# Scattered rows, the last tile's adds and the row load of a ViT layer's expert kernel, each placed anew in the engines' written-out order

## The chip, the cores and the metric

The kernel runs as one program on one core of a Trainium2 chip. The metric is device time in microseconds, the median of three runs. One further execution was profiled; all rows below are of that one.

## The reference

The reference takes 64 images of 12 channels and 224x224 pixels through one layer of a vision transformer, in float32.

```python
pooled = x.reshape(64, 12, 14, 16, 14, 16).sum(axis=(3, 5))       # 196 tokens an image
h = einsum('bcij,ce->bije', pooled, cw).reshape(64, 196, 192)
# attention, 12 heads of 16: the softmax is replaced by 1 + qk + qk^2/2, relu, divided by its sum
h = h + attn(layernorm(h)) @ w_proj + b_proj
# experts: 8, two for each token by a softmax over router logits, their weights renormalised
z = layernorm(h)
for e in range(8):
    out += w_e * (gelu(z @ w1[e] + b1[e]) @ w2[e] + b2[e])        # 192 -> 768 -> 192
h = h + out
```

## The kernel before

**Steps.** The images are taken in 16 steps of four. A step pools its images (28 sums on VectorE, the name `P` in the lists below, line 1057, from 14 chunks of `x` that the queue of SyncE loads, line 467), makes the tokens' features, the attention and the router (`S1` to `S11`, `T`, `R`, `V`), and at its end scatters each token twice into a table in memory, `rows_d`, which has a list for each expert. The scatter is `Q0` to `Q3` on GpSimd: each issues four indirect DMAs (line 611), 16 a step. `P(s, p)` on VectorE pools for step `s + 1`; `P` on SyncE waits at every second one until that sum is done and then loads a further chunk (line 502).

**Tiles.** From step 4 on, the table is worked off beside the steps, three tiles of 512 rows a step, 48 tiles in all and nine half tiles at the end. VectorE picks the expert that has most rows left (`L`, line 1262, which writes `seli`). SyncE loads the 512 rows into `xr` (line 515) and the expert's `w1` (line 524), both for the tile after next, each into one of three buffers. TensorE transposes the rows (`X0`, `X1`, line 791), multiplies by `w1` in six chunks (`M0` to `M5`, line 951) and by `w2` in six (`N0` to `N5`, line 982). ScalarE has the GELU (line 716), casts (`W`, `X`) and the scaling of the result by its gate (`Y`, line 749). VectorE subtracts (`X`, `Z`) and keeps the tokens' numbers (`I`, line 1324, tile `ridx`). GpSimd adds the 512 results to the output, by four indirect DMAs a tile (`A`, line 622).

**Order.** No scheduler decides anything: `ORDER` names, for the three tiles of a step, all stages in a fixed order, and `tiles_do` walks it once for each engine, calling those stages for which that engine has a handler. So every engine executes its share of one common list in order, and waits on semaphores between engines. A name with `<` belongs to the tile before the one whose list it stands in. The first list belongs to the first tile of a step (its `M0` and `M1` stand at the end of the step before, in the fourth list), the fourth holds what is left of a step's third tile. `STEP_ALONE` is the order of the first three steps, `LAST` that of the fourth, `TAIL_ORDER` that of the tiles after the last step.

**The row load.** In SyncE's `load_rows`, a load for the lists up to `listed` steps waits for the pick, for the buffer (`s_xt`, `s_idx`), for all scatters of the steps before (`d_scat`) and for their residual output (`d_h1`). In the first tile of a step it is the first that needs the scatter of the step just ended. It is called by `L` on SyncE, and `J` (load of `w1`) follows it in the same queue, then the `P` of the chunk loads.

**The adds.** `A(j)` waits until the adds of tile `j - 1` have landed (`d_add`), tells the others so (`s_free`), then waits for the scaled results and issues its four adds. `Y(j)` and `I(j)` wait for `s_free`.

Of the kernel before, what the change touches and what calls it, by code (L numbers as in the profile page):

```python
# [36 lines left out]
B, C, IMG, PATCH = 64, 12, 224, 16  # L37
# [26 lines left out]
MC = FF // 128  # L64
# [47 lines left out]
def constants():  # L112
# [15 lines left out]
    for i in range(U):  # L128
# [30 lines left out]
STEP_ALONE = """S3 P P P P P P P P P P P P P P P P S4 S5 P P S6.0 S6.1 P S6.2 P S6.3 S7.0 P P S7.1 P P S8.0 P S8.1 P S8.2 P P S8.3  # L159
    T1 S10 T2 R V.0 V.1 S11 V.2 V.3 S9 Q0 Q1 Q2 Q3""".split()  # L160
ORDER = [
    """S1 M2 S2 P P L J P N0 N1 N2 X0 M3 W0 X1 S3 N3 P Z0 P P S4 P I M4 M5 W1 P P Z1 P P P Y N4 S5 N5""".split(),
    """M0 M1 M2 X0 S6.0 P S6.1 N0 N1 S6.2 P M3 X1 N2 P N3 W0 P S6.3 S7.0 <A S7.1 Z0 P P S8.0 L M4 M5 J S8.1 P P W1 P Z1 P""".split(),
    """M0 S8.2 S8.3 S10 R <A P <N4 <N5 <Y M1 M2 <I W0 V.0 S11 N0 P X0 Z0 M3 V.1 N1 V.2 N2 P X1 S9 V.3 W1 M4 Q0 Q1 Q2
       I P L Q3 Z1 P P M5""".split(),
    """M0 <A <Y <N3 <N4 <N5 <J M1""".split(),
]
LAST = """S3 P P P P P P P P P P S4 S5 P P P G0 S6.0 S6.1 S6.2 S6.3 S7.0 P S7.1 P G4 P P S8.0 S8.1 S8.2 S8.3 S10
    R V.0 V.1 V.2 P V.3 P P P S11 P G2 G1 S9 Q0 P Q1 Q2 Q3 P G3 P P P P""".split()
TAIL_ORDER = [  # L170
    """N0 M2 X0 W0 Z0 M3 X1 L J N1 M4 M5 W1 Z1""".split(),
    """M0 M1 <N2 <Y M2 <N3 <N4 <N5 <I N0 N1 X0 M3 L X1 N2 J M4 I W0 Z0 W1 Z1 M5 <A N3 N4 N5""".split(),
    """M0 <Y <A M1 M2 X0 W0 Z0 N0 M3 X1 N1 M4 M5 N2 L J A N3 N4 I W1 Z1 N5 Y""".split(),
    """M0 M1""".split(),
]
PARTS = CHUNKS * HALVES
# [4 lines left out]
def vit_layer(nc, x, cw, w_qkv, w_proj, b_proj, router, w1, b1, w2, b2, consts, padids, out):  # L181
# [3 lines left out]
    with ExitStack() as ctx:  # L185
# [3 lines left out]
        def sem(name):  # L189
            return ctx.enter_context(nc.semaphore(name))  # L190
# [132 lines left out]
        def given(engine, name, ins):  # L323

            ins.then_inc(s_set[engine], 1)

        def set_wait(eng, engine, name):
            eng.wait_ge(s_set[engine], SETUP[engine].index(name) + 1)
# [9 lines left out]
        s_gts, s_phTs = sem("moments_copied"), sem("phiT_copied")  # L338
        s_gw, s_gws = sem("gw_ready"), sem("gw_copied")
        s_u, s_us = sem("u_ready"), sem("u_copied")  # L340
        s_num, s_att = sem("num_ready"), sem("att_ready")
        s_turn, s_tA, s_tB = sem("att_turned"), sem("attT_by_act"), sem("attT_by_dve")
# [4 lines left out]
        s_pick = sem("tile_picked")  # L347
# [4 lines left out]
        s_h, s_hT = sem("hidden_ready"), sem("hidden_gelu")  # L352
# [13 lines left out]

        in_tail = [False]
        at_end = [False]
        rank_bank = [2]

        def groups(j):

            if isinstance(j, int):
                return TP if j < MIDDLE else TU
            return TU if in_tail[0] else TP
# [7 lines left out]
        def adds_before(j):  # L383
            if groups(j) == TP:
                return j * (16 * TP) + 16 * TP
            return (j - MIDDLE) * (16 * TU) + 16 * TP * (MIDDLE + 1)
# [15 lines left out]
        def tiles_do(eng, handlers, s=None, i=None, with_tiles=True, with_step=True, pooling=True, last=False):  # L402

            part = 0
            rank_bank[0] = 2 if with_tiles or last else 6
            lists = [LAST if last else STEP_ALONE]
            if with_tiles:
                lists = TAIL_ORDER if at_end[0] else ORDER
            for b, names in enumerate(lists):
                for name in names:  # L410
                    before = name[0] == "<"
                    if name[before] in "LJKMWZXNYAI":
                        if with_tiles and name[before] in handlers:
                            now[:] = [i, b - before]
                            handlers[name[before]](i * TILES_PER_STEP + b - before, (b - before) % 3,
                                                   *([int(name[before + 1:])] if name[before + 1:] else []))
                    elif name[0] == "P":
                        if with_step and pooling and "P" in handlers:
                            handlers["P"](s, part)
                        part += 1  # L420
                    elif with_step:
                        stage, quarter = (name.split(".") + [""])[0:2] if name[0] != "Q" else ("Q", name[1:])
                        if stage in handlers:
                            handlers[stage](s, *([int(quarter)] if quarter else []))
# [29 lines left out]
        def wait_first(eng, signal, value):  # L454

            eng.wait_ge(signal, value)
            eng.sem_inc(s_waits, 1)
# [5 lines left out]
        def _(sp):  # L463
# [52 lines left out]
                             .rearrange("(p n) c -> p n c", n=g)).then_inc(d_rows[buf], 16)  # L516

            def load_w1(j, buf, first=False):
                e = sp.value_load(seli[0:1, buf, 0:1], min_val=0, max_val=NE - 1)
                if not first:  # L520
                    wait_first(sp, s_w1l, 2 * j - 3)
                    wait_first(sp, s_hT, j * MC - 2 * MC + 2)
                for q, landed in enumerate((d_w1[buf], d_late[buf])):
                    sp.dma_start(w1r[:, buf, q].rearrange("p a f -> p (a f)"),
                                 w1[bass.ds(e, 1), :, q * 2 * HF:(q + 1) * 2 * HF]
                                 .rearrange("b p f -> p (b f)")).then_inc(landed, 16)
                sp.dma_start(b1s[:, buf], b1[bass.ds(e, 1)]
                             .rearrange("b p m -> p (b m)")).then_inc(d_late[buf], 16)
                sp.dma_start(b2t[0:3, buf], b2_d[bass.ds(e, 1)]
                             .rearrange("b k c -> k (b c)")).then_inc(d_late[buf], 16)  # L530
# [1 line left out]
            listed = [None]  # L532
            steps_left = [True]

            def L(j, b):
                load_rows(j + 2, (b + 2) % 3, listed[0])

            def J(j, b):
# [13 lines left out]
                    load_rows(j, j, PRO - 1, first=True)  # L552
                    load_w1(j, j, first=True)

            handlers = {"P": P, "L": L, "J": J, "S10": S10, "G4": G4}
            for s in range(PRO):
                tiles_do(sp, handlers, s=s, with_tiles=False, last=s == PRO - 1)
            with sp.Fori(PRO, STEPS - 2) as s:
# [30 lines left out]
        @block.gpsimd  # L589
        def _(pool):  # L590
            pool.sem_inc(s_free, 2)
            given("pool", "zeros", nc.gpsimd.memset(pad[:], 0.0))
            nc.gpsimd.memset(phi[:, :, 0:1], 1.0)
            nc.gpsimd.memset(att[:, :, ATT - 1:ATT], 1.0)
            nc.gpsimd.memset(mask[:], 0.0)
            nc.gpsimd.memset(ones[:], 1.0)
            nc.gpsimd.memset(cwT[:, :, 0:1], 0.0)
            nc.gpsimd.memset(b2t[:], 0.0)
            given("pool", "fills", nc.gpsimd.memset(rstd1[:], 1.0))
            pool.wait_ge(d_w, 16 * 7)  # L600
            set_wait(pool, "pool", "zeros")
            given("pool", "pad", nc.gpsimd.tensor_copy(pad[:, :, ROW - 1:ROW].bitcast(I32), padi[:].unsqueeze(2)))

            def Q(s, q):

                if q == 0:
                    wait_first(pool, s_norm, s * 4 + 4)
                    wait_first(pool, s_slots, s + 1)
                for t in (2 * q, 2 * q + 1):
                    for k in range(2):  # L610
                        pool.indirect_dma_start(  # L611
                            rows_d, bass.IndirectOffsetOnAxis(ap=sloti[:, k * NT + t:k * NT + t + 1], axis=0),
                            rows[:, t, :], None).then_inc(d_scat, 16)

            def A(j, b):
                g = groups(j)
                pool.wait_ge(d_add, adds_before(j))
                pool.sem_inc(s_free, 1)
                pool.wait_ge(s_idx, j + 1)
                wait_first(pool, s_ys, j * TP + 2 * TP)  # L620
                for n in range(g):
                    pool.indirect_dma_start(  # L622
                        out, bass.IndirectOffsetOnAxis(ap=ridx[:, b, n:n + 1], axis=0),
                        ys[:, b, n, :], None, compute_op=ALU.add).then_inc(d_add, 16)

            def Z(j, b, q):
                if at_end[0] or b in LOW_BY_DVE:
                    return
                nb = (b + 1) % 3
                cols = slice(q * FF // 2, (q + 1) * FF // 2)  # L630
                if q == 0 and b - 1 in LOW_BY_DVE:
                    pool.wait_ge(s_w1l, j * 2 + 2)
                pool.wait_ge(s_w1h, j * 2 + 3 + q)
                nc.gpsimd.tensor_tensor(w1l[:, :, cols], w1r[:, nb, q], w1h[:, :, cols].bitcast(F32),  # L634
                                        ALU.subtract).then_inc(s_w1l, 1)

            def G0(s):
                wait_first(pool, d_pad, 32)
                for n in range(TP):
                    pool.indirect_dma_start(  # L640
                        out, bass.IndirectOffsetOnAxis(ap=padi[:, n:n + 1], axis=0),
                        pad[:, n, 0:E], None, compute_op=ALU.add).then_inc(d_add, 16)

            def G1(s):
                Z(-1, -1, 0)
                Z(-1, -1, 1)

            schedule(pool, {"Q": Q, "A": A, "Z": Z, "G0": G0, "G1": G1})


        @block.scalar
# [757 lines left out]
```

## Time and profile before

| | |
|---|---|
| median of three runs | 1332.27 us (1332.2 to 1333.57) |
| the profiled execution | 1336.65 us, of which its span is 1334.7 us |
| TensorE matmul busy | 1217.7 us, 91% of the span |
| VectorE busy | 952.5 us, 71% |
| ScalarE busy | 596.2 us, 45% |
| GpSimd busy | 596.9 us, 45% |
| mean granted TensorE clock | 0.951 of full speed |
| the 16 DMA engines | 213 GB/s over the span |

Busy time counts the union of an engine's instructions. In a timeline a row has start, duration, engine, line, operation, tiles and count, and in brackets the idle time of the engine before it with what ended it; an engine with "q" is its sequencer, which also issues DMAs. A row with a count merges instructions that follow each other. Times in the program's columns are from the start of the span.

### The profile page before, as it was taken

The numbers are of one execution on the slowest core, as the hardware profiler recorded it, in microseconds if no ns is written. First come the engines' busy times: TensorE is split into PE (matmuls) and PEld (weight loads), VectorE is DVE, ScalarE is ACT, GpSimd is POOL, SyncE is SP. The second block draws the span as 40 slices with busy tenths as digits, with TensorE's granted clock in tenths as the row PEclk, the third lists the DMA queues.
The fourth block names the chain that finished last, engine by engine and source line by source line (L and its number), as shares of the span: only waits on it lengthen the run. The fifth ranks groups of instructions, "written<-read, shape, count | busy, mean of one in ns | idle before, by whom it ended". The sixth has DMA issues, their size and how long they took to land.

```text
span 1334.7 us, 26707 instructions
## 1 busy us (share of the span) xinstructions
PE 1217.7 (91%) x7299; PEld 1079.3 (81%) x7299; DVE 952.5 (71%) x3405; ACT 596.2 (45%) x1127; POOL 596.9 (45%) x485
## 2 busy tenths in 40 slices
PE   4767666999999999999999999999999899999886
PEld 3766555888888888888888888888889789889875
DVE  6799988787878787878787978797946333333453
ACT  0212223454545454545454545454545444445554
POOL 0004425526454646454546454546473643333422
PEclk9986566999999999999999999999999999999998
DMA  8688878687878787878787878888554854454544
GB/s 302 256 281 307 302 282 280 216 259 234 255 242 246 244 245 240 245 244 244 242 249 245 241 244 245 244 246 247 123 124 87 223 111 94 99 106 90 119 113 107
DMA packets 126504, 284.41 MB, mean 213 GB/s; under 512 B 24773, under 2 KB 70454, under 8 KB 126454
## 3 DMA queue, kind: packets, MB, share of 16 engines
q1 hardware_dynamic: 83350, 242.56, 54.0%
q0 software_dynamic: 43104, 41.25, 18.7%
q8 instruction: 23, 0.38, 0.1%
q14 instruction: 27, 0.22, 0.1%
HBM read 228.79 MB, written 54.95 MB: 213 GB/s over the span
## 4 chain that ended last, share of the span: by engine, by line
PE 52%; DVE 33%; issue 7%; DMA 3%; SPq 2%; ACT 1%; DVEq 0%; POOLq 0%; ACTq 0%; POOL 0%
PE ps L982 20%; PE ps L951 16%; DVE red L1057 12%; PE ps L791 5%; PE ps L898 3%; DVE stats L1185 2%; DVE w1l L1317 2%; PE ps L887 2%; PE ps L877 2%; PE ps L865 1%; PE ps L855 1%; DVE topi L1194 1%; DMA w1r<-L_ffn_w 1%; PE ps L980 1%; PE ps L922 1%
## 5 line engine op out<-in xcount | busy, mean ns | idle before, releaser
L622 POOL DMA_INDIRECT result<-ys,ridx x210 | 331.3, 1578 | 445.2 <-ACT ys L749 267.9
L982 PE MATMUL ps<-w2a,hid 128*128 x2520 | 451.3, 327 | 1.8 <-ACT hid L716 1.8
L982 PEld LDWEIGHTS ps<-w2a,hid 128*128 128x128 f32 x2520 | 413.6, 190 | 12.6 <-issue 2.6
L611 POOL DMA_INDIRECT rows_d<-rows,sloti x256 | 253.6, 991 | 258.8 <-issue 205.4
L1057 DVE TENSOR_REDUCE red<-xbuf 128x21 f32<-128x672 f32 x448 | 358.8, 840 | 8.1 <-DMA xbuf<-x 7.0
L716 ACT ACTIVATE hid<-ps,b1s 128x512 f32<-128x512 f32 (+1 forms) x344 | 222.9, 654 | 270.8 <-PE ps L951 214.6
L951 PE MATMUL ps<-xh,w1h 128*128 128x512 f32 (+1 forms) x344 | 155.6, 452 | 20.6 <-POOL w1l L634 9.3
L1294 DVE TENSOR_TENSOR xl<-ps,xh 128x512 fp32r<-128x512 f32 (+1 forms) x58 | 37.0, 638 | 174.1 <-ACT xh L735 174.1
L1317 DVE TENSOR_TENSOR w1l<-w1r,w1h 128x768 fp32r<-128x768 f32 x114 | 108.1, 953 | 46.5 <-ACT w1h L728 46.3
L951 PE MATMUL ps<-xb,w1h 128*128 128x512 f32 (+1 forms) x344 | 130.4, 379 | 0.0
L951 PE MATMUL ps<-xh,w1l 128*128 128x512 f32 (+1 forms) x344 | 130.2, 379 | 0.0
L951 PE MATMUL ps<-xb,w1l 128*128 128x512 f32 (+1 forms) x344 | 130.2, 378 | 0.0
L951 PE MATMUL ps<-xl,w1h 128*128 128x512 f32 (+1 forms) x344 | 130.1, 378 | 0.0
L749 ACT ACTIVATE ys<-ps,gate 128x192 f32<-128x192 f32 x210 | 71.5, 422 | 76.7 <-PE ps L982 76.7
L728 ACT CAST w1h<-w1r 128x768 fp32r<-128x768 f32 x116 | 95.5, 830 | 13.6 <-DMA w1r<-L_ffn_w 6.9
L951 PEld LDWEIGHTS ps<-xh,w1h 128*128 128x128 f32 x344 | 65.2, 190 | 38.5 <-issue 12.6
L791 PE MATMUL ps<-cst,xr 128*128 128x128 f32 (+1 forms) x428 | 66.1, 273 | 13.5 <-DMA xr<-rows_d 6.7
L951 PEld LDWEIGHTS ps<-xb,w1l 128*128 128x128 f32 x344 | 65.2, 190 | 13.0
L951 PEld LDWEIGHTS ps<-xb,w1h 128*128 128x128 f32 x344 | 65.3, 190 | 12.9
L951 PEld LDWEIGHTS ps<-xh,w1l 128*128 128x128 f32 x344 | 65.1, 189 | 12.7
L791 PEld LDWEIGHTS ps<-cst,xr 128*128 128x128 f32 (+1 forms) x428 | 53.0, 141 | 23.6 <-DMA xr<-rows_d 6.9
L951 PEld LDWEIGHTS ps<-xl,w1h 128*128 128x128 f32 x344 | 65.6, 191 | 4.8
(165 smaller groups left out, 1582.4 us busy)
## 6 DMA issues: line engine op xcount, KB each, us to landing
xbuf<-x SPq DMA_DIRECT2D x224, 672.0 KB, 6.6
w1r<-L_ffn_w SPq DMA_DIRECT2D x118, 384.0 KB, 5.1
xr<-rows_d SPq DMA_DIRECT2D x48, 402.0 KB, 3.4
result<-h1s SPq DMA_DIRECT2D x32, 294.0 KB
w2a<-L_ffn_w SPq DMA_DIRECT2D x8, 576.0 KB, 7.6
rows_d<-rows,sloti POOLq DMA_INDIRECT x256
rows_d<-pad SPq DMA_DIRECT2D x9, 402.0 KB, 6.0
result<-ys,ridx POOLq DMA_INDIRECT x210, 5.0
```

Of the source, the lines that this page charges most:

```text
L611: pool.indirect_dma_start(rows_d, bass.IndirectOffsetOnAxis(ap=sloti[:, k * NT + t:k * NT + t + 1], axis=0), rows[:, t, :], None).then_inc ...
L622: pool.indirect_dma_start(out, bass.IndirectOffsetOnAxis(ap=ridx[:, b, n:n + 1], axis=0), ys[:, b, n, :], None, compute_op=ALU.add).then_i ...
L716: nc.scalar.activation(hid[:, m % 3, 0:128 * g], ps[:, bank(b, f"M{m}"), 0:128 * g], ACT.Gelu, bias=b1s[:, b, m:m + 1]).then_inc(s_hT, 1)
L728: copy(w1h[:, :, cols], w1r[:, nb, q]).then_inc(s_w1h, 1)
L749: nc.scalar.activation(ys[:, b, i, :], yout(g, b, i), ACT.Copy, scale=gate[:, b, i:i + 1]).then_inc(s_ys, TP // g)
L791: return nc.tensor.transpose(dst, src, ident[0:n, 0:n])
L898: last = mm(ps[0:TOK, NUMB[q], (t % 2) * NV:(t % 2 + 1) * NV], phiT[:, t * TOK:(t + 1) * TOK], us[:, :, t % IPS, :], start=True, stop=True)
L951: last = mm(ps[:, bank(b, f"M{m}"), 0:128 * g], w, r, start=i == 0, stop=i == len(parts) - 1)
L982: last = mm(yout(g, b, n), hid[:, m % 3, cols], w, start=False, stop=m == MC - 1 and n % 2 == 1)
L1057: V.tensor_reduce(red[:, p * SUMS:(p + 1) * SUMS], xbuf[:, k % XSLOTS, h], AX.X, ALU.add).then_inc(s_pooled, 1)
L1294: V.tensor_tensor(xl[:, nb, 0:128 * g], ps[:, bank(b, "X0"), 0:128 * g], xh[:, nb, 0:128 * g].bitcast(F32), ALU.subtract).then_inc(s_xd, 1)
L1317: V.tensor_tensor(w1l[:, :, cols], w1r[:, nb, q], w1h[:, :, cols].bitcast(F32), ALU.subtract).then_inc(s_w1l, 1)
```

## The change

`load_rows` leaves `L` on SyncE and gets a name of its own, `B`. In the first list `B` stands after the twelfth `P`, far behind `L` and `J`; everywhere else it stands at or right after `L`. `load_w1` gets a wait for the pick. `I` in the first list goes from before `M4` to before `B`. On GpSimd, `A` is split into `F` (wait for the landed adds, `s_free`) and `A`; in the first lists of the steady state the pair for a step's third tile goes to after `H5`, where `H` with a number waits until TensorE has done that chunk of the tile (`s_h`). `H6`, `H8` and `H9` stand between the scatter groups `Q0` to `Q3` and wait for `M0`, `M2` and `M3` of the next step's first tile; in the first three steps the groups wait instead for copies of the next step. `H` does nothing after the last step.

```diff
--- before.py
+++ after.py
@@ -159,18 +159,18 @@
 STEP_ALONE = """S3 P P P P P P P P P P P P P P P P S4 S5 P P S6.0 S6.1 P S6.2 P S6.3 S7.0 P P S7.1 P P S8.0 P S8.1 P S8.2 P P S8.3
     T1 S10 T2 R V.0 V.1 S11 V.2 V.3 S9 Q0 Q1 Q2 Q3""".split()
 ORDER = [
-    """S1 M2 S2 P P L J P N0 N1 N2 X0 M3 W0 X1 S3 N3 P Z0 P P S4 P I M4 M5 W1 P P Z1 P P P Y N4 S5 N5""".split(),
-    """M0 M1 M2 X0 S6.0 P S6.1 N0 N1 S6.2 P M3 X1 N2 P N3 W0 P S6.3 S7.0 <A S7.1 Z0 P P S8.0 L M4 M5 J S8.1 P P W1 P Z1 P""".split(),
-    """M0 S8.2 S8.3 S10 R <A P <N4 <N5 <Y M1 M2 <I W0 V.0 S11 N0 P X0 Z0 M3 V.1 N1 V.2 N2 P X1 S9 V.3 W1 M4 Q0 Q1 Q2
-       I P L Q3 Z1 P P M5""".split(),
-    """M0 <A <Y <N3 <N4 <N5 <J M1""".split(),
+    """S1 M2 S2 P P L J P N0 N1 N2 X0 M3 W0 X1 S3 N3 P Z0 P P S4 P M4 M5 W1 P P Z1 P P P I B Y N4 S5 N5""".split(),
+    """M0 M1 M2 X0 S6.0 P S6.1 N0 N1 S6.2 P M3 X1 N2 P N3 W0 P S6.3 S7.0 <F <A S7.1 Z0 P P S8.0 L B M4 M5 J S8.1 P P W1 P Z1 P""".split(),
+    """M0 S8.2 S8.3 S10 R <F <A P <N4 <N5 <Y M1 M2 <I W0 V.0 S11 N0 P X0 Z0 M3 V.1 N1 V.2 N2 P X1 S9 V.3 W1 M4 Q0 H6 Q1 H8 Q2
+       I P L B H9 Q3 Z1 P P M5""".split(),
+    """M0 <Y <N3 <N4 <N5 <J M1 H5 <F <A""".split(),
 ]
 LAST = """S3 P P P P P P P P P P S4 S5 P P P G0 S6.0 S6.1 S6.2 S6.3 S7.0 P S7.1 P G4 P P S8.0 S8.1 S8.2 S8.3 S10
     R V.0 V.1 V.2 P V.3 P P P S11 P G2 G1 S9 Q0 P Q1 Q2 Q3 P G3 P P P P""".split()
 TAIL_ORDER = [
-    """N0 M2 X0 W0 Z0 M3 X1 L J N1 M4 M5 W1 Z1""".split(),
-    """M0 M1 <N2 <Y M2 <N3 <N4 <N5 <I N0 N1 X0 M3 L X1 N2 J M4 I W0 Z0 W1 Z1 M5 <A N3 N4 N5""".split(),
-    """M0 <Y <A M1 M2 X0 W0 Z0 N0 M3 X1 N1 M4 M5 N2 L J A N3 N4 I W1 Z1 N5 Y""".split(),
+    """N0 M2 X0 W0 Z0 M3 X1 L B J N1 M4 M5 W1 Z1""".split(),
+    """M0 M1 <N2 <Y M2 <N3 <N4 <N5 <I N0 N1 X0 M3 L B X1 N2 J M4 I W0 Z0 W1 Z1 M5 <F <A N3 N4 N5""".split(),
+    """M0 <Y <F <A M1 M2 X0 W0 Z0 N0 M3 X1 N1 M4 M5 N2 L B J F A N3 N4 I W1 Z1 N5 Y""".split(),
     """M0 M1""".split(),
 ]
 PARTS = CHUNKS * HALVES
@@ -366,7 +366,7 @@
 
         in_tail = [False]
         at_end = [False]
-        rank_bank = [2]
+        rank_bank, lone = [2], [False]
 
         def groups(j):
 
@@ -402,14 +402,15 @@
         def tiles_do(eng, handlers, s=None, i=None, with_tiles=True, with_step=True, pooling=True, last=False):
 
             part = 0
-            rank_bank[0] = 2 if with_tiles or last else 6
+            lone[0] = not with_tiles and not last
+            rank_bank[0] = 6 if lone[0] else 2
             lists = [LAST if last else STEP_ALONE]
             if with_tiles:
                 lists = TAIL_ORDER if at_end[0] else ORDER
             for b, names in enumerate(lists):
                 for name in names:
                     before = name[0] == "<"
-                    if name[before] in "LJKMWZXNYAI":
+                    if name[before] in "LBJHFMWZXNYAI":
                         if with_tiles and name[before] in handlers:
                             now[:] = [i, b - before]
                             handlers[name[before]](i * TILES_PER_STEP + b - before, (b - before) % 3,
@@ -516,6 +517,7 @@
                              .rearrange("(p n) c -> p n c", n=g)).then_inc(d_rows[buf], 16)
 
             def load_w1(j, buf, first=False):
+                wait_first(sp, s_pick, j + 1)
                 e = sp.value_load(seli[0:1, buf, 0:1], min_val=0, max_val=NE - 1)
                 if not first:
                     wait_first(sp, s_w1l, 2 * j - 3)
@@ -532,7 +534,7 @@
             listed = [None]
             steps_left = [True]
 
-            def L(j, b):
+            def B(j, b):
                 load_rows(j + 2, (b + 2) % 3, listed[0])
 
             def J(j, b):
@@ -552,7 +554,7 @@
                     load_rows(j, j, PRO - 1, first=True)
                     load_w1(j, j, first=True)
 
-            handlers = {"P": P, "L": L, "J": J, "S10": S10, "G4": G4}
+            handlers = {"P": P, "B": B, "J": J, "S10": S10, "G4": G4}
             for s in range(PRO):
                 tiles_do(sp, handlers, s=s, with_tiles=False, last=s == PRO - 1)
             with sp.Fori(PRO, STEPS - 2) as s:
@@ -606,22 +608,33 @@
                 if q == 0:
                     wait_first(pool, s_norm, s * 4 + 4)
                     wait_first(pool, s_slots, s + 1)
+                elif lone[0]:
+                    wait_first(pool, (s_gts, s_us, s_tA)[q - 1], (s + 2, s + 2, s * 2 + 3)[q - 1])
                 for t in (2 * q, 2 * q + 1):
                     for k in range(2):
                         pool.indirect_dma_start(
                             rows_d, bass.IndirectOffsetOnAxis(ap=sloti[:, k * NT + t:k * NT + t + 1], axis=0),
                             rows[:, t, :], None).then_inc(d_scat, 16)
 
-            def A(j, b):
-                g = groups(j)
+            def F(j, b):
+
                 pool.wait_ge(d_add, adds_before(j))
                 pool.sem_inc(s_free, 1)
+
+            def A(j, b):
+
+                g = groups(j)
                 pool.wait_ge(s_idx, j + 1)
                 wait_first(pool, s_ys, j * TP + 2 * TP)
                 for n in range(g):
                     pool.indirect_dma_start(
                         out, bass.IndirectOffsetOnAxis(ap=ridx[:, b, n:n + 1], axis=0),
                         ys[:, b, n, :], None, compute_op=ALU.add).then_inc(d_add, 16)
+
+            def H(j, b, m):
+
+                if not at_end[0]:
+                    wait_first(pool, s_h, j * MC + m + 1)
 
             def Z(j, b, q):
                 if at_end[0] or b in LOW_BY_DVE:
@@ -645,7 +658,7 @@
                 Z(-1, -1, 0)
                 Z(-1, -1, 1)
 
-            schedule(pool, {"Q": Q, "A": A, "Z": Z, "G0": G0, "G1": G1})
+            schedule(pool, {"Q": Q, "H": H, "F": F, "A": A, "Z": Z, "G0": G0, "G1": G1})
 
 
         @block.scalar
```

## Rows read from the trace of the kernel before

**Rows 1.** The page: its first line.
```profile
span 1334.7 us, 26707 instructions
```

**Rows 2.** Windows: stretch, length, busy PE PEld DVE ACT POOL, PEclk, DMA share, GB/s.
```profile
435.36:502.10 66.74, 65.84 (x406) 58.64 (x406) 55.50 (x197) 33.52 (x63) 34.64 (x29) 1.00 0.83 244
460.00:470.00 10.00, 10.00 (x62) 9.46 (x61) 7.14 (x14) 3.08 (x5) 3.01 (x2) 1.00 1.04 378
90.19:131.83 41.64, 28.46 (x141) 24.43 (x141) 38.83 (x133) 9.43 (x20) 15.50 (x16) 0.59 0.84 301
1060.00:1110.00 50.00, 48.82 (x268) 43.42 (x267) 16.67 (x63) 23.77 (x43) 21.25 (x14) 1.00 0.50 107
```

**Rows 3.** Waits of PE from 368 to 1030 us: total, times, longest.
```profile
PE ps L855 <- DVE red L1057: 3.5, 10, 0.4
```

**Rows 4.** Timeline of PE, one step: S1, M3, the end of M5, X0.
```profile
435.36 1.28 PE L855 MATMUL ps<-mixg,red 128*98 128x96 f32 x12 [0.36 <-DVE red L1057]
...
442.27 0.48 PE L951 MATMUL ps<-xh,w1h 128*128 128x512 f32 x1
...
451.32 0.40 PE L951 MATMUL ps<-xb,w1l 128*128 128x512 f32 x1
...
459.62 0.60 PE L791 MATMUL ps<-cst,xr 128*128 128x128 f32 x4
```

**Rows 5.** Timeline of DVE in the same step.
```profile
436.68 0.26 DVE L1140 COPY att<-ps 98x96 f32<-98x96 f32 x1 [1.29 <-PE ps L855]
...
441.57 1.60 DVE L1057 TENSOR_REDUCE red<-xbuf 128x21 f32<-128x672 f32 x2
...
454.48 2.36 DVE L1057 TENSOR_REDUCE red<-xbuf 128x21 f32<-128x672 f32 x3
461.01 0.69 DVE L1294 TENSOR_TENSOR xl<-ps,xh 128x512 fp32r<-128x512 f32 x1 [4.17 <-ACT xh L735]
...
478.02 0.13 DVE L1285 CAST seli<-pick 1x1 int32<-1x1 f32 x1
```

**Rows 6.** Timeline of SyncE's queue in the same step.
```profile
443.38 0.34 SPq L467 DMA_DIRECT2D xbuf<-x  x1
452.81 0.33 SPq L515 DMA_DIRECT2D xr<-rows_d  x1
...
479.43 0.33 SPq L515 DMA_DIRECT2D xr<-rows_d  x1
```

**Rows 7.** Waits of SyncE's queue, whole span: total, times, longest.
```profile
SPq L457 <- DMA rows_d<-rows,sloti: 78.1, 13, 8.5
```

**Rows 8.** Chunk loads issued at 475.21, 467.09 and 435.48: KB, us to landing.
```profile
xbuf<-x SPq DMA_DIRECT2D x1, 672.0 KB, 4.1
...
xbuf<-x SPq DMA_DIRECT2D x1, 672.0 KB, 5.1
...
xbuf<-x SPq DMA_DIRECT2D x1, 672.0 KB, 6.0
```

**Rows 9.** Row loads (tile xr) from 435 to 975 us, 24 of them.
```profile
DMA to landing us min/median/max: 3.1/3.4/3.8
```

**Rows 10.** Timeline of SyncE's queue and of PE, after the last step.
```profile
1055.01 0.35 SPq L515 DMA_DIRECT2D xr<-rows_d  x1
...
1059.13 0.66 PE L791 MATMUL ps<-cst,xr 128*128 128x128 f32 x4 [2.65 <-DMA xr<-rows_d]
```

**Rows 11.** Timeline of POOL: first scatter of a step, first add behind the 16.
```profile
430.47 1.00 POOL L611 DMA_INDIRECT rows_d<-rows,sloti  x1 [4.83 <-DVE sloti L1243]
...
451.36 1.62 POOL L622 DMA_INDIRECT result<-ys,ridx  x1 [0.30 <-issue]
```

**Rows 12.** Timelines of POOL and ACT in the fourth step.
```profile
205.46 0.95 POOL L611 DMA_INDIRECT rows_d<-rows,sloti  x1 [0.30 <-issue]
...
206.29 0.48 ACT L686 COPY attA<-ps 103x392 f32<-103x392 f32 x1 [7.02 <-PE ps L791]
...
225.57 0.56 ACT L735 CAST xh<-ps 128x512 fp32r<-128x512 f32 x1
```

More of the change, by code:

```diff
@@ L613, in Q @@
                             rows[:, t, :], None).then_inc(d_scat, 16)
+            def F(j, b):
+                pool.wait_ge(d_add, adds_before(j))
+                pool.sem_inc(s_free, 1)
             def A(j, b):
                 g = groups(j)
-                pool.wait_ge(d_add, adds_before(j))
-                pool.sem_inc(s_free, 1)
                 pool.wait_ge(s_idx, j + 1)
```

## The prediction

> **What bounds the kernel now.** I read the page first (shares of the engines), then the busy time by windows, then the waits of TensorE, and only then timelines of one step. From step 4 to step 15 the kernel is bound by TensorE: a step takes 66.74 us, and TensorE computes in 65.84 of them, at a granted clock of 1.00 [rows 2]. The reader is to see there that 0.90 us of idle time a step is all that the steady state can give back. The waits say what this idle time is: ten waits for VectorE's last pooling sum, none over 0.4 us, and no wait for a DMA between 368 and 1030 us [rows 3] (every line of that view names VectorE). So a transfer that TensorE needs is in time today, and a change can cost much more here than it can bring: TensorE has no slack to hide a stall in.
>
> Then I laid the timelines of TensorE, VectorE and SyncE's queue of one step over each other, from its `S1` at 435.36. Two chains run side by side from there. TensorE goes through its list and reaches `X0` of the second list, the transposes of the step's third tile, at 459.62 [rows 4]. VectorE starts at 436.68, as soon as `S1` is done, works without a wait that I can see until the twelfth pooling sum ends at 454.48 + 2.36 = 456.84, and only then stands idle for 4.17 us, waiting for the copy of those same transposes [rows 5]. It is a full engine up to that sum, not an idle one. The rows of that third tile are loaded at 452.81 today [rows 6], and a row load lands 3.1 to 3.8 us after its issue [rows 9], so by 456.6 at the latest: some 3 us ahead of `X0`.
>
> **The change, part by part.**
>
> *The row load of the first list, from `L` to `B`.* It was held up at `L` by the scatter: SyncE's queue waited 78.1 us in all at 13 such places [rows 7]. That wait goes away from in front of `J` and the chunk loads. But `B` stands behind the twelfth `P`, and `P` on SyncE waits until VectorE has done that sum. The new time of issue is therefore counted from VectorE's 456.84:
> - SyncE starts a chunk load 0.21 us after the sum it waits for (441.57 + 1.60 = 443.17 to 443.38) [rows 5, 6]: 457.05.
> - This issue takes 0.34 [rows 6]: 457.39.
> - The path through `load_rows`, from a pick that it had waited for (478.02 + 0.13) to the issue at 479.43, takes 1.28 [rows 5, 6]: 458.67, against 452.81 today, 5.9 us later and 0.95 us ahead of the transposes.
>
> Landing is bounded from both sides. Alone, at the shortest of [rows 9], 3.1 us: 461.77. Now however a chunk of 672 KB is issued 1.6 us ahead in the same queue, which the load of today doesn't have. A chunk lands after 4.1 us, 5.1 or 6.0 [rows 8]; the middle of the first two, 4.6, gives 461.65, and the 402 KB behind it take 1.09 us at the 378 GB/s that the engines moved when they were full [rows 2]: 462.74. With the 6.0 it is 464.14. So the stall at `X0`, counted from 459.62 [rows 4], is 2.2 us at least, 3.1 as I take it, and 4.5 at most. I take the middle because the chunk ahead is certain, while the 6.0 comes from a load at 435.48 [rows 8], amid a burst of scatters [rows 11], and there is none at 457.
>
> That a late row load stops TensorE, and at which distance, is shown once in the trace: after the last step a load issued at 1055.01 made the transposes wait 2.65 us, and they began 4.12 us after the issue [rows 10]. From 458.67 that distance would give 462.79, the same as my middle.
>
> How often: in steps 4 to 14, which load chunks; in step 15 no chunk is loaded any more, and `B` waits for the scatter as `L` does now. That is 11 times, and nothing takes it back, since both chains begin anew at the next `S1` and TensorE has but 0.90 us of idle time a step. 11 x 3.1 = 34 us; the bounds are 11 x 2.2 = 24 and 11 x 4.5 = 50.
>
> The Trainium skill has a price for one DMA (DMA: Bandwidth & Descriptors, "Anatomy of one DMA"): about 2.0 us and the bytes over 436 GB/s, so as an estimate from that page 2.9 us for 402 KB, a stall of 2.0 us and 22 us in all. The trace's 3.1 to 3.8 [rows 9] are above it and decide. The same page ("Queues, rings and completion order") says that one engine consumes its descriptors in ring order, which speaks for the chunk being ahead of the rows; that no row here shows for just this pair.
>
> *`J` and the chunk loads, earlier.* By up to 8.5 us a step [rows 7]. TensorE waits for no DMA there, and VectorE's sums run without a gap, so this is worth nothing; the most it could bring is the step's idle time, 0.90 us. The added wait for the pick in `load_w1` stands right behind a `load_rows` that has waited for the same pick, except in the first list, where it takes over the wait that `L` had: nothing.
>
> *Scatters in four groups.* 16 scatters run from 430.47 to 451.36, 1.31 us each [rows 11]. Groups end at 435.7, 440.9 and 446.2. `M0` stands ahead of `S1` in TensorE's order, so it is done by 435.4; `M2` is between `S1` and `M3`, at the latest at 442.27; `M3` begins at 442.27 [rows 4] and is done some 2 us later (five matmuls of at most 0.48). So at most one group starts late, by at most 1.4 us, and only if `M2` ends at its bound; likelier the waits pass at once. Nothing, since in the new order nobody needs the end of the scatter until 458.
>
> *`H5`, `F`, `A` of the third tile.* `M5` ends at 451.32 + 0.40 = 451.72 [rows 4]; the first add is issued at 451.36 today [rows 11]. So 0.4 us later. Behind it on GpSimd wait the adds of the next tile, and that engine is busy for 34.64 of 66.74 us [rows 2]: nothing, 5 us over twelve steps were that cover gone.
>
> *`I` of the first list, later.* It now needs `F`, so `M5`, at 451.7, and VectorE gets to it at 456.84, where it has 4.17 us to spare [rows 5]: nothing. Moving it out of the way shortens the chain to the twelfth sum by less than 0.1 us.
>
> *The first four steps.* VectorE is the full engine there, 38.83 of 41.64 us [rows 2]. The last group of step 2 waits for a copy that ends at 206.29 + 0.48 = 206.77, while its first scatter ran at 205.46: 1.3 us later, and the first two row loads with it. ScalarE turns to these rows only at 225.57 [rows 12], so between 0 and 1.3 us once; I take 0.
>
> Sum: 34 us. Against the profiled execution, 1336.65 us with a span of 1334.7 [rows 1], that is 1370.7; that execution is 4.4 us above the median of the runs shown, and against the median of 1332.27 it is 1366.
>
> **The rivals.**
> - *The load is hidden anyway.* It would have to land by 459.6, so to be issued by 456.5 even at 3.1 us, before the twelfth sum is done. For it speaks only that the queue is freed of its longest wait. Against it stands the order itself. 1332, no change.
> - *Faster.* The end of the scatter wait lets `w1`, the chunks and thus VectorE run ahead, and the 0.90 us of idle time go in 11 steps: 9.9 us, 1322. It takes the same condition as the first rival, rows landed by 459.6, and that VectorE's last sum before `S1` comes 0.4 us earlier. Against it: no engine in the steady state waits for these loads.
> - *The clock falls with the stall.* A step in the beginning shows a granted clock of 0.59, not far above the lower level of 1.2 GHz (0.5), while the steady state shows 1.00, the upper level of 2.4 GHz [rows 2]. If every stall lowered the clock for the some 21 us until the third list, a step would lose 21 x (1/0.59 - 1) = 15 us more, 160 in all: 1526. Against it: behind the stall of 2.65 us at 1059.13, the window from 1060 to 1110 shows 1.00 [rows 2, 10]. A stall over 4 us is not in the steady state's trace, so it is not excluded.
> - *GpSimd's new waits bind.* If `H5` let the adds slip so far that `F` reached `I` after 461, VectorE would stop there. It needs 9 us more than the 0.4 found, and would cost 11 times what is over; I give it no time of its own beyond the range.
>
> **How the numbers follow.** Forecast 0.86: the stall, 1366. Hidden 0.04. Faster 0.05. Clock, or a stall well above 4.5 us, 0.05. The forecast's own bounds are 1332 + 24 = 1356 and 1332 + 50 = 1382. For the range I take 0.4 us a stall more on the short side (the path through `load_rows` finds all its waits passed, and may be shorter than the 1.28) and a little above: 1350 to 1384. Faster and slower are counted from 0.2% (2.7 us), which is about what a measurement of this kernel tells from no change: faster 0.05, same 0.04, slower 0.91.
>
> **What would show it.** In the profile after: a wait of TensorE at line 791 for the rows, 11 times, 2 to 4.5 us each, at the second `X0` of a step and nowhere else in the steady state; steps of 69 to 71 us instead of 66.7; the row load of the first list issued behind the last chunk load of that list, not before `w1`; the wait for the scatter in SyncE's queue all but gone; the third tile's adds within 1 us of their old place; VectorE's 4.2 us of idle time ahead of that tile's `xl` grown to some 7. The prediction is wrong if this row load goes out earlier than 3 us ahead of the time at which TensorE comes to the transposes, or if the granted clock falls below 1.00 in the steps.

## The result, and the profile after

The changed kernel takes 1426.2 us (median of 8 runs, 1424.91 to 1432.42) against 1332.87 for the kernel before beside it: a ratio of 1.0707, 95% interval 1.0693 to 1.0722. It is slower, as forecast, but by 93 us in place of 34, and outside the range. The profiled execution has a span of 1424.9 us, 90.2 more than before.

Where the time went is read in four views. First the waits of TensorE in steps 5 to 14 (309 to 1050 us; total, times, longest), which [rows 3] answers to:

```profile
PE ps L804 <- DMA xr<-rows_d: 56.4, 10, 6.2
PE ps L868 <- DVE red L1070: 3.2, 10, 0.4
```

The wait for the rows is there, once a step, but it is 5.6 us long and not 3.1. The old wait for the pooling sum is unchanged. Second, SyncE's queue in one step, which starts with `S1` at 535.18, and the wait for scatters over the whole span, beside [rows 6, 7]:

```profile
543.20 0.34 SPq L468 DMA_DIRECT2D xbuf<-x  x1
546.73 0.85 SPq L526 DMA_DIRECT2D w1r<-L_ffn_w  x2
...
548.90 8.17 SPq L468 DMA_DIRECT2D xbuf<-x  x5
558.67 0.34 SPq L516 DMA_DIRECT2D xr<-rows_d  x1
```

```profile
SPq L458 <- DMA rows_d<-rows,sloti: 8.7, 2, 4.5
```

The row load goes out 23.49 us after `S1`; 458.67 - 435.36 = 23.31 was forecast. Ahead of it two halves of the expert's weights and five chunks were sent within 10.3 us. In the kernel before, where the queue stood still for the scatter until the row load, these loads were sent behind it (at 452.81 in [rows 6]), from 454.20 on:

```profile
454.20 0.85 SPq L524 DMA_DIRECT2D w1r<-L_ffn_w  x2
...
456.32 3.13 SPq L467 DMA_DIRECT2D xbuf<-x  x5
```

Third, how long these took to land (issues from 549 to 558.7: operation, count, KB each, median us to landing):

```profile
xbuf<-x SPq DMA_DIRECT2D x5, 672.0 KB, 6.0
xr<-rows_d SPq DMA_DIRECT2D x1, 402.0 KB, 5.8
```

The rows land 5.8 us after their issue in this step, against 3.1 to 3.8 in [rows 9]; it is one of the quicker steps, as the row loads of steps 5 to 14 take 5.8 to 7.0, 6.5 in the mean. Fourth, TensorE around the wait, and the busy time by windows (stretch, length, busy of PE, PEld, DVE, ACT, POOL, granted clock, DMA share, GB/s):

```profile
564.62 1.11 PE L804 MATMUL ps<-cst,xr 128*128 128x128 f32 x4 [5.00 <-DMA xr<-rows_d]
```

```profile
535.18:559.60 24.42, 24.42 (x161) 21.19 (x161) 18.98 (x61) 11.31 (x20) 17.09 (x16) 1.00 0.89 294
559.60:564.60 5.00, 0.03 (x1) 0.00 (x0) 0.00 (x0) 0.69 (x1) 2.01 (x2) 0.87 1.00 298
564.60:571.00 6.40, 6.38 (x24) 5.66 (x25) 3.29 (x8) 0.59 (x1) 3.97 (x3) 0.57 0.28 27
571.00:580.00 9.00, 8.71 (x60) 8.16 (x59) 5.44 (x10) 3.07 (x5) 2.21 (x2) 1.00 0.60 123
...
535.18:609.86 74.68, 68.77 (x406) 60.73 (x406) 55.45 (x197) 33.74 (x63) 35.45 (x29) 0.95 0.75 218
460.16:535.18 75.02, 68.27 (x405) 60.35 (x405) 55.37 (x197) 33.58 (x63) 35.36 (x29) 0.95 0.76 217
```

The DMA engines are full while TensorE stands (share 1.00 in the second line) and nearly so before (0.89). Behind the wait the granted clock is 0.57, near the lower level of 1.2 GHz, for 6.4 us: the transposes take 1.11 us where [rows 4] has 0.60. Then it is 1.00 again. The step is 74.68 us long with the same work; TensorE is busy 2.9 us longer in it than in [rows 2] and idle 5.0 us longer. Over all, from the first `S1` of step 4 to that of step 15, 11 steps took 1060.1 - 235.0 = 825.1 us, so 75.0 each, where the kernel before took 969.0 - 234.6 = 734.4, 66.8 each. Of 8.2 us a step 5.6 are waiting; the 2.6 left I put down to the slow clock, as TensorE is busy 2.9 us longer in this step and 2.4 in the one ahead of it (last line) than in [rows 2]. 11 x 8.2 = 90 is the whole difference of the spans.

### The profile page after: what moved, and what is told of

Its sections match the earlier page's. It is cut to its first block, busy times and chain, and to the rows that moved or that the text cites. A ratio compares the mean times of both kernels' runs of the same rounds, so it can differ in the third digit from the quotient of the medians.

```text
span 1424.9 us, 26860 instructions
## 1 busy us (share of the span) xinstructions
PE 1246.0 (87%) x7299; PEld 1099.3 (77%) x7299; DVE 952.2 (67%) x3405; ACT 598.0 (42%) x1127; POOL 602.0 (42%) x485
## 4 chain that ended last, share of the span: by engine, by line
DVE 44%; PE 33%; issue 10%; DMA 7%; SPq 3%; ACT 1%; DVEq 1%; POOLq 0%; ACTq 0%; POOL 0%
DVE red L1070 18%; PE ps L995 13%; PE ps L964 8%; DMA xr<-rows_d 5%; PE ps L804 4%; PE ps L911 3%; DVE w1l L1330 3%; DVE stats L1198 2%; DVE phi L1166 2%; DVE topi L1207 1%; PE ps L868 1%; DVE newton L1135 1%; DVE newton L1137 1%; DVE xl L1307 1%; DVE rstd L1140 1%
## 5 line engine op out<-in xcount | busy, mean ns | idle before, releaser
L995 PE MATMUL ps<-w2a,hid 128*128 x2520 | 456.2, 329 | 1.8 <-ACT hid L729 1.8
L995 PEld LDWEIGHTS ps<-w2a,hid 128*128 128x128 f32 x2520 | 419.9, 193 | 14.2 <-issue 5.4
L615 POOL DMA_INDIRECT rows_d<-rows,sloti x256 | 261.7, 1022 | 261.3 <-issue 197.5
L804 PE MATMUL ps<-cst,xr 128*128 128x128 f32 (+1 forms) x428 | 72.0, 291 | 74.1 <-DMA xr<-rows_d 67.4
L748 ACT CAST xh<-ps 128x512 fp32r<-128x512 f32 (+1 forms) x58 | 31.7, 547 | 128.9 <-PE ps L804 128.8
L911 PE MATMUL ps<-us,phiT 91*98 91x204 f32 x256 | 77.8, 464 | 4.1 <-ACT us L695 3.9
```

Source lines behind the costliest of these rows:

```text
L615: pool.indirect_dma_start(rows_d, bass.IndirectOffsetOnAxis(ap=sloti[:, k * NT + t:k * NT + t + 1], axis=0), rows[:, t, :], None).then_inc ...
L804: return nc.tensor.transpose(dst, src, ident[0:n, 0:n])
L911: last = mm(ps[0:TOK, NUMB[q], (t % 2) * NV:(t % 2 + 1) * NV], phiT[:, t * TOK:(t + 1) * TOK], us[:, :, t % IPS, :], start=True, stop=True)
L995: last = mm(yout(g, b, n), hid[:, m % 3, cols], w, start=False, stop=m == MC - 1 and n % 2 == 1)
```

## The experiments

All were run beside the kernel before on the same chip; ratios are against it, with 95% intervals. The questions: is it the row load alone; what makes it land late; and is the second part the clock.

**The row load alone, from both sides.** `back` puts `B` behind `L` again; `alone` takes the kernel before and moves the row load only.

```diff
# back, against the changed kernel
-S1 M2 S2 P P L J P ... Z1 P P P I B Y N4 S5 N5
+S1 M2 S2 P P L B J P ... Z1 P P P I Y N4 S5 N5
# alone, against the kernel before
-... L J P ... S4 P I M4 M5 W1 P P Z1 P P P Y N4 S5 N5      (SyncE loads the rows at L)
+... L J P ... S4 P I M4 M5 W1 P P Z1 P P P B Y N4 S5 N5    (SyncE loads the rows at B)
```

> The changed kernel with the row load of the first list back where it was, right behind the pick; scatter groups, moved adds and the later I stay. Theory: the whole loss hangs on the late row load, so 1333 us, steps of 66.7 us, no wait for rows at the transposes. Rival: the waits between scatter groups or the moved adds cost part of it; then 1340 us or more, and GpSimd's waits in the steps show where.

> The kernel before with the late row load alone (and the wait for the pick that goes with it); scatters, adds and I stay as they were. Theory: 1426 us as the whole change, stalls of 5 to 6 us at the transposes. Rival: the row load lands late because the moved adds now run beside it; then with the adds at their old place, some 1 us earlier in the step, it lands sooner, stalls fall to about 4 us and the time to 1400 us or less.

`back` took 1334.06 us, 1.0017 (1.0006 to 1.0028); `alone` 1427.3 us, 1.0717 (1.0694 to 1.0741). The waits of TensorE in `alone`, steps 5 to 14, are those of the whole change, and a step of `back` is as long as in [rows 2]:

```profile
PE ps L792 <- DMA xr<-rows_d: 56.4, 10, 6.3
```

```profile
434.46:501.14 66.68, 65.84 (x406) 58.65 (x406) 55.38 (x197) 33.47 (x63) 35.37 (x29) 1.00 0.82 244
```

So the scatter groups, the moved adds and the later `I` cost together what `back` leaves, 0.17% (at most 0.28%), and the row load makes all the rest. Where in `back` those 2 us would be, its profile does not show.

**The queue, or the adds beside it.** `before_last` moves `B` ahead of the twelfth sum, `before_z1` ahead of the tenth. `rows_first` keeps it waiting for the twelfth, but sends the rows ahead of that sum's chunk; `rows_clear` sends the chunks of the sixth, eighth and tenth sum behind the rows too. `adds_later` holds the four adds of the third tile back until `M2` of the second list.

```diff
# before_last               # before_z1
-... Z1 P P P I B Y ...     -... W1 P P Z1 P P P I B Y ...
+... Z1 P P B P I Y ...     +... W1 P P B Z1 P P P I Y ...
# rows_first: P on SyncE, for the twelfth sum (p == 11)
     sp.wait_ge(s_pooled, s * PARTS + PARTS + p + 1)
+    load_rows(...)                    # the load that B made
     load_chunk(...)
# rows_clear, in addition
+    if p in (5, 7, 9): return         # their chunks are sent right behind the rows
# adds_later
-... M1 H5 <F <A
+... M1 H5 <F H8 <A
```

> The changed kernel with the row load ahead of the last of the twelve pooling sums, so behind the chunk load of the tenth, some 1.6 us earlier in the step and with one chunk less ahead of it. Theory: stalls of some 3.5 us a step, between the 1.1 us that left the granted clock at 1.00 and the 5.7 us that lowered it. If the clock falls as before, 11 x (3.5 + 2.7) and so 1401 us; if it stays, 1371 us. Rival (landing does not hang on the queue): stalls of 4.1 us and more, 1378 to 1407 us.

> The changed kernel with the row load two thirds of the way back: ahead of the last three pooling sums of the first list, so issued about 4 us earlier in the step. Theory: landing takes what is ahead in the queue plus 3.4 us, and each us of earlier issue takes one us off the stall: some 1.5 us of wait a step, 1350 us if the clock stays up at so short a stall, 1380 us if it falls. Rival: the load lands late for reasons of its time in the step (adds beside it), then the stall is 0, 1333 us, or more than 3 us, over 1366 us.

> The changed kernel with the row load and the last chunk load behind the same pooling sum exchanged: the rows wait for that sum as in the change, but are issued ahead of its chunk. Theory (what is ahead in the queue sets the landing): one chunk less ahead, 1.7 us, and 0.4 us earlier issue, so stalls of 3.6 us in place of 5.7 and a time of 1372 us at full clock, 1402 us if the clock falls. Rival (the adds and scatters beside it set the landing): it lands some 6.5 us after the issue as before, stalls 5.3 us, 1420 us.

> As the exchange of row load and last chunk load, with the three chunk loads before it moved behind the row load too, so that none of them is ahead of it in the queue; the pooling sum that it waits for is the same. Theory: it lands 3.1 to 3.8 us after its issue as everywhere in the kernel before, stalls are 2.0 to 2.7 us, 1355 to 1362 us at full clock, up to 1391 us if the clock falls. Rival (adds and scatters beside it): over 5 us to landing, over 1376 us.

> The changed kernel with the four adds of a step's third tile held until TensorE has done M2 of the second list, just ahead of the transposes that wait for the rows, so that no add shares the DMA engines with the row load on its way. Theory (the loads ahead in the same queue set its landing): nothing changes, stalls of 5.7 us and 1426 us. Rival (the adds beside it): it lands 1.5 to 3 us earlier, stalls under 4.2 us, 1410 us or less.

Issue (us after `S1`) and landing (us after the issue) are means of the row loads of steps 5 to 14, read from each run's trace; the waits are the sum over these ten steps.

| kernel | us | ratio (interval) | waits for rows, us | issue | landing |
|---|---|---|---|---|---|
| the change | 1426.2 | 1.0707 (1.0693 to 1.0722) | 56.4 | 23.4 | 6.5 |
| `before_last` | 1396.76 | 1.0516 (1.0478 to 1.0554) | 34.4 | 22.0 | 5.8 |
| `before_z1` | 1355.3 | 1.0188 (1.0149 to 1.0226) | 9.3 | 20.4 | 4.9 |
| `rows_first` | 1401.86 | 1.0531 (1.0513 to 1.0548) | 38.0 | 23.0 | 5.1 |
| `rows_clear` | 1359.98 | 1.0212 (1.0195 to 1.0229) | 19.1 | 22.9 | 3.3 |
| `adds_later` | 1411.75 | 1.0593 (1.0571 to 1.0616) | 43.6 | 23.5 | 5.2 |

The row load's landing in `rows_clear` (a step from 373.9, issue at 396.80), the waits of its steps 5 to 14, and the windows of some 3.6 us ahead of the issue there and in the change (last two numbers: DMA share and GB/s):

```profile
xr<-rows_d SPq DMA_DIRECT2D x1, 402.0 KB, 3.2
```

```profile
PE ps L817 <- DMA xr<-rows_d: 19.1, 10, 2.6
```

```profile
393.00:396.70 3.70, 3.70 (x24) 3.35 (x23) 2.33 (x4) 2.37 (x7) 3.09 (x3) 1.00 0.53 58
```

```profile
555.00:558.60 3.60, 3.60 (x19) 3.10 (x19) 1.60 (x4) 2.82 (x8) 1.64 (x2) 1.00 0.98 323
```

With the same sum waited for and the same adds and scatters in the step, the rows land after 3.2 us once those four chunks are not ahead of them, though the four are sent within 3.3 us right behind them; the wait of 1.9 us a step is what 22.9 us (issue) + 3.3 (landing) leave over 24.3 (transposes). So the queue ahead is what makes the landing late. The Trainium skill has a rule that fits (DMA: Bandwidth & Descriptors, "Queues, rings and completion order": an engine consumes its descriptors in ring order), and these runs agree. `rows_first` shows the share of the last chunk: 38.0 in place of 56.4, 1.8 us a step, of which 0.5 are the earlier issue (23.0 after `S1`). `before_last` came near the number for stalls of 3.5 us with a clock that falls (1401). The rival of the adds was not empty, though: in `adds_later` the wait fell to 4.4 us a step, which neither theory's number was (5.7, or under 4.2). So the adds beside it cost the row load some 1.3 us of landing (6.5 to 5.2) while the queue ahead is full; in `rows_clear`, with three adds issued in the 5.4 us ahead of it and the fourth right behind, it lands in 3.3 all the same. `before_z1` had shorter stalls than expected, 0.9 us and not 1.5, though it was issued only 3 us earlier and not 4; its runs lay between 1348 and 1361 us, wider than the others, and the waits are those of the fastest.

**The clock.** `fill` and `fill_half` let TensorE compute through the wait.

```diff
# in X(j, b, q) of TensorE; fill: 32, fill_half: 16
+if q == 0 and b == 1 and not at_end[0] and not first:
+    for _ in range(32):
+        mm(ps[:, 1, 0:E], w2a[:, 0, 0, 0:128], w2a[:, 0, 1, :], start=True, stop=True)
 if q == 0:
     pe.wait_ge(d_rows[nb], loads_to(1, 16))
```

> The changed kernel with 32 extra matmuls of 192 columns (some 5.2 us, results unused) ahead of the transposes that wait, in steps 4 to 15, so that TensorE computes through most of the stall. Theory: of the 8.4 us that a step lost, 5.7 are the wait and 2.7 a granted clock that falls in the wait and stays low for some 7 us; with TensorE kept busy it stays at 1.00, steps take 72.3 us in place of 75.0, and the time is about 1401 us, 5 us of these from the last step that had no stall. Rival: the matmuls behind the stall are slow for another reason (traffic of the DMA engines); then the time stays at 1426 us or rises to 1431.

> The changed kernel with 16 extra matmuls ahead of the waiting transposes (32 took 10.4 us, so some 5.2 us; results unused), in steps 4 to 15. Theory: TensorE computes through nearly the whole wait, the granted clock stays at 1.00 and a step takes 66.7 + 5.8 us, so 1333 + 11 x 5.8 + 5.2 = 1402 us, 24 us less than the change without the extra work. Rival (the slow matmuls behind the wait are not the clock's): 1426 us or more.

`fill` took 1460.28 us, 1.0964 (1.094 to 1.0989), as the extra work was twice what I had counted: 10.4 us a step, longer than the wait. Its windows, the step, the extra work and the 6.8 us behind it:

```profile
543.47:620.63 77.16, 76.25 (x469) 69.05 (x469) 55.49 (x197) 33.65 (x63) 34.61 (x29) 1.00 0.72 211
567.80:578.20 10.40, 10.40 (x66) 10.38 (x65) 0.00 (x0) 0.69 (x1) 5.18 (x4) 1.00 0.60 150
578.20:585.00 6.80, 6.80 (x43) 6.29 (x42) 4.48 (x11) 0.65 (x2) 2.55 (x2) 1.00 0.37 40
```

The step is 66.7 + 10.4, no more, at a clock of 1.00 throughout. `fill_half`, with 5.2 us of extra work in the wait, took 1403.39 us, 1.0541 (1.0524 to 1.0559), 23 us less than the change without it. Its step, the 6.5 us behind the extra work, and the waits left in steps 5 to 14:

```profile
524.82:597.07 72.25, 71.27 (x437) 63.79 (x437) 55.43 (x197) 33.66 (x63) 35.42 (x29) 1.00 0.77 225
554.52:561.00 6.48, 6.48 (x39) 6.06 (x40) 4.05 (x10) 0.59 (x1) 4.23 (x3) 1.00 0.30 30
```

```profile
PE ps L804 <- DMA xr<-rows_d: 3.6, 7, 1.0
```

So work that nobody needs made the changed kernel faster, by about what the clock had cost: 11 x 2.6 = 29 us less the last step's 5. Behind the extra work the transfers are those of the change (30 GB/s against 27), and TensorE does 39 matmuls where the change did 24: the slow matmuls are the clock's, not the memory's.

**A version that keeps the freed queue.** `early` puts `B` behind the sixth sum, where the scatter has just landed.

```diff
-... Z0 P P S4 P M4 M5 W1 P P Z1 P P P I B Y ...
+... Z0 P P B S4 P M4 M5 W1 P P Z1 P P P I Y ...
```

> The changed kernel with the row load of the first list after its sixth pooling sum: behind the weight load and two chunk loads that today wait for the scatter, but about when the scatter has landed, so issued where the kernel before issues it, some 17.5 us after S1. Theory: the freed queue is worth nothing, the rows land 1 us later than before behind the chunks but still ahead of the transposes at 24.3 us; 1333 us, within 0.2% of the kernel before. Rival (weights and chunks that come earlier help): up to 9.9 us less, 1323 us. Third: the chunks ahead delay it beyond the transposes, 1 us a step and 1345 us.

It took 1343.27 us, 1.0077 (1.0062 to 1.0093): the third answer. In the profiled execution (1349.66 us, the slowest of its six) the row load went out 20 to 22 us after `S1` in nine of steps 5 to 14, not 17.5, as the scatter itself landed later; the queue's waits name it, and TensorE waited for the rows in eight of these steps, 8.8 us in all:

```profile
SPq L458 <- DMA rows_d<-rows,sloti: 44.1, 13, 5.0
```

In one step, from 442.42, the last scatter and SyncE's queue around it:

```profile
457.96 0.96 POOL L615 DMA_INDIRECT rows_d<-rows,sloti  x1 [0.30 <-issue]
```

```profile
453.98 0.85 SPq L526 DMA_DIRECT2D w1r<-L_ffn_w  x2
...
456.14 2.72 SPq L468 DMA_DIRECT2D xbuf<-x  x2
463.94 0.34 SPq L516 DMA_DIRECT2D xr<-rows_d  x1
```

From the end of that last issue (458.92) to the row load are 5.0 us; in the kernel before it was 452.81 less some 451.06 (the first add in [rows 11] less the 0.30 ahead of it), 1.8 us. `back` has the same scatter groups as `early` and needs 1.9 us, from 517.62 to 519.49. Between the last scatter and the row load the DMA engines were full in `early` and nearly empty in `back`:

```profile
458.92:463.94 5.02, 5.02 (x44) 4.87 (x43) 4.92 (x8) 2.42 (x6) 3.37 (x4) 1.00 0.86 284
```

```profile
517.62:519.49 1.87, 1.87 (x19) 1.87 (x18) 1.87 (x4) 1.32 (x2) 0.82 (x1) 1.00 0.15 42
```

The weights and chunks, sent earlier, run beside the scatter that the rows have to wait for. None of the versions beat the kernel before.

## Why the prediction was wrong in size

*The mechanism and its place held.* The row load is issued behind the twelfth sum, 23.5 us after `S1` (23.3 forecast), and stops TensorE at the transposes of the third tile in 11 steps and not in the last. `back` and `alone` show that nothing else counts. The groups, `H5` with `F` and `A`, and `I` were set at nothing and cost nothing beside it, up to the 0.17% of `back`; `J` and the chunk loads earlier were set at nothing too, and they are what failed, as the next paragraph and the last one say. The third tile's first add went out 17.5 us after `S1`, against 16.0 before and 16.4 forecast, half a us more than the 1 us named as its sign, and nothing waited for it.

*The term that failed first: landing.* I let one chunk be ahead of the rows, at the landing time of a chunk alone, 4.6 us, and added 1.09 us. That gave 4.1 us from issue to landing; it was 5.8 in the step shown and 6.5 in the mean of steps 5 to 14, so the stall was 5.6 us and not 3.1, and 11 x 2.5 = 28 us of the miss are this. What I did not count follows from my own first sentences on the row load: the queue freed at `L` sends the weights and chunks that it had held back just ahead of the row load, so each chunk lands behind another, and adds run beside them. `rows_clear` gives the price without the four chunks ahead, a wait of 1.9 us, just under my lower bound of 2.2; of the other 3.7, 3.2 are the longer landing (6.5 against 3.3) and the rest is the later issue (23.4 against 22.9). The price of 2.9 us that the prediction takes from the Trainium skill (DMA: Bandwidth & Descriptors, "Anatomy of one DMA") is fitted there to DMAs that GpSimd issues, while this load is SyncE's; the sum did not use it. My upper bound of 4.5 us took a longer landing for one chunk, but never two in a row.

*The rival I gave too little: the clock.* It stood at 0.05 together with longer stalls, on the evidence of one stall of 2.65 us behind which the clock stayed up [rows 2, 10]. It fell in these steps, for 6.4 us and not the 21 that I had priced, and cost some 2.6 us a step, 29 in all, the other half of the miss. Without it the time would have been about 1333 + 11 x 5.6 = 1395, still above the range.

*One nothing with the wrong sign.* That the loads leave earlier I called worth nothing. `early` shows a cost: they slow the scatter that the row load waits for, and the kernel is 0.8% slower although the row load stands where that scatter used to have landed.

## What to carry to other kernels

A wait at the head of a queue also keeps what stands behind it out of the way of others: before moving a load behind freed traffic, count the landing with everything that the queue will then have sent, not with the landing time that the load has today. Where one engine is full, a stall can be priced twice, once as the wait and once as the work behind it at the lower clock, and that second price is measured by filling the wait with useless work. Issuing the urgent load ahead of the bulk ones was worth about as much here as issuing it some us earlier: with the same signal waited for, `rows_clear` took 66 us less than the change, and `before_z1`, whose row load goes out 3 us earlier with two chunks fewer ahead, 71.

## What the runs showed of the hardware

How far a stall lowers the clock is not a matter of its length alone. Three fences show windows of about 6.4 us right behind a stall, each line from one step: `before_z1` with a stall of 1.06 us, `rows_clear` with 1.74 and with 1.73, `before_last` with 3.09. The change itself, with 5.0, had 0.57 in such a window (above).

```profile
532.55:539.00 6.45, 6.45 (x39) 6.03 (x40) 4.02 (x10) 0.59 (x1) 0.97 (x1) 1.00 0.69 172
```

```profile
400.10:406.50 6.40, 6.40 (x38) 6.00 (x39) 3.97 (x10) 0.58 (x1) 0.00 (x0) 1.00 0.99 342
468.80:475.20 6.40, 6.40 (x30) 5.93 (x31) 3.29 (x8) 0.58 (x1) 0.00 (x0) 0.73 1.00 337
```

```profile
553.85:560.25 6.40, 6.40 (x30) 5.94 (x31) 3.29 (x8) 0.59 (x1) 2.45 (x2) 0.73 0.39 66
```

After the same stall of 1.7 us, with the same work behind it and the DMA engines as full (0.99 and 1.00), the clock was 1.00 in one step and 0.73 on average in another; that second step took 70.37 us, the first 68.70. The Trainium skill (TensorE: Matmul & The Clock Gate, "Part 1: The HAM clock gate") says that the clock follows how busy the engine was recently and that the points at which the chip looks are not tied to the kernel; the two steps agree with that, but no run here shows those points, and what decided between them is open.
